# First-layer experts of an audio tower: scatter into four zeroed regions, store then add, in place of adding into one residual

### Which function is being tuned?

```python
h = conv1d(x) + bias                                   # 6000 tokens of 128
h = h + causal_attention(layernorm(h))
h = h + token_choice_experts(layernorm(h))             # first layer's experts
h = h + sigmoid_attention(layernorm(h))                # 8 heads
h = h + top1_experts(layernorm(h))

def token_choice_experts(x):                           # E=8, CAP=1024
    probs = softmax(x @ Wr, axis=0)                    # over the tokens
    vals, idx = top_k(probs.T, 1024)                   # 1024 tokens for each expert
    out_e = gelu(x[idx] @ W1 + b1) @ W2 + b2
    return zeros_like(x).at[idx].add(vals * out_e)     # a token may be chosen by several experts
```

### What does the change do?

Four regions in DRAM, each as large as the residual, are zeroed during the first stage: GpSimd clears one SBUF tile, and SyncE stores it 32 times. Experts 0 and 2 write region 0, 1 and 3 region 1, 4 and 6 region 2, 5 and 7 region 3. The first expert of a region stores its rows (bypass); the second adds to them, and waits for the first to have landed. SyncE loads the residual back into SBUF early in the expert stage, and VectorE adds 18 pieces to it there: all batches of regions 0 and 1, and the first two batches of region 2. The other 14 pieces (six batches of region 2, eight of region 3) are added in the second layer, ahead of the statistics of their batch. From the third expert on, the weights are loaded from ScalarE's queue in place of SyncE's.

```diff
+REGION_OF = (0, 1, 0, 1, 2, 3, 2, 3)
+REGIONS = max(REGION_OF) + 1
+LATE_RING = 4
+EARLY_BATCHES = 2
...
+def in_batch(rows, n):
+    return rows[n * SEQ:(n + 1) * SEQ, :].rearrange("(p i) d -> p i d", i=TILES)
+def completed(region):
+    return max(e for e in range(EXPERTS) if REGION_OF[e] == region)
+def early_pieces():
+    return [(r, n) for r in range(REGIONS - 2) for n in range(BATCH)] + [(REGIONS - 2, n) for n in range(EARLY_BATCHES)]
+def late_pieces():
+    return [(r, n) for n in range(BATCH) for r in range(REGIONS - 2, REGIONS) if (r, n) not in early_pieces()]
+def load_late_piece(sp, T, regions, piece):
+    r, n = late_pieces()[piece]
+    if piece >= LATE_RING:
+        sp.wait_ge(T.late_added, piece - LATE_RING + 1)
+    sp.dma_start(T.addend[piece % LATE_RING][:], in_batch(regions[r], n)).then_inc(T.addend_loaded[piece % LATE_RING], 16)
...
+            def fill_regions(b):
+                row = SEQ * b
+                for region in regions:
+                    sp.dma_start(region[bass.ds(row, SEQ), :].rearrange("(p i) d -> p (i d)", i=TILES), nothing[:])\
+                        .then_inc(regions_filled, 16)
...
                         load_x(sp, src)
+                    fill_regions(b + 1)
...
+            pool.memset(nothing[:], 0.0).then_inc(nothing_made, 1)
...
+        def load_weights(eng, e):
+            parity = e % 2
+            wait(eng, y_read, PER_EXPERT * (e - 1))
...
-            for r in range(RING):
-                sp.wait_ge(scattered[r], 64 * (GROUPS // RING))
-            load_residual(sp, T, h2_rows, 0, T.h3_loaded[0])
+            load_weights(sp, 0)
+            load_weights(sp, 1)
+            sp.wait_ge(y_read, 1)
+            for n in range(BATCH):
+                sp.dma_start(T.resid[:, n * TILES:(n + 1) * TILES, :], in_batch(h2_rows, n)).then_inc(resid_loaded, 16)
+            for piece, (r, n) in enumerate(PIECES):
+                if n == 0:
+                    wait_landed(completed(r))
+                wait(sp, added, piece - ADDENDS + 1)
+                sp.dma_start(addend[piece % ADDENDS][:], in_batch(regions[r], n)).then_inc(addend_loaded[piece % ADDENDS], 16)
+            wait_landed(EXPERTS - 1)
+            load_late_piece(sp, T, regions, 0)
...
-                if G and G % PER_EXPERT == 0:
-                    for last in range(G - PER_EXPERT, G):
-                        pool.wait_ge(scattered[last % RING], 64 * (last // RING + 1))
+                e = G // PER_EXPERT
+                adds = REGION_OF[e] in REGION_OF[:e]
+                if adds and G % PER_EXPERT == 0:
+                    before = max(n for n in range(e) if REGION_OF[n] == REGION_OF[e])
+                    for first in range(PER_EXPERT * before, PER_EXPERT * (before + 1)):
+                        pool.wait_ge(scattered[first % RING], 64 * (first // RING + 1))
                 pool.wait_ge(y_scaled, G + 1)
                 for i in range(GROUP):
                     pool.indirect_dma_start(
-                        out=h2_rows[:, :], out_offset=bass.IndirectOffsetOnAxis(ap=ids_out[:, G % RING, i:i + 1], axis=0),
-                        in_=ys[:, G % RING, i, :], in_offset=None, compute_op=ALU.add).then_inc(scattered[G % RING], 16)
+                        out=regions[REGION_OF[e]][:, :],
+                        out_offset=bass.IndirectOffsetOnAxis(ap=ids_out[:, G % RING, i:i + 1], axis=0),
+                        in_=ys[:, G % RING, i, :], in_offset=None,
+                        compute_op=ALU.add if adds else ALU.bypass).then_inc(scattered[G % RING], 16)
...
+                if G % PER_EXPERT == 1 and 2 <= G // PER_EXPERT + 1 < EXPERTS:
+                    load_weights(act, G // PER_EXPERT + 1)
...
+            def add(piece):
+                r, n = PIECES[piece]
+                batch = T.resid[:, n * TILES:(n + 1) * TILES, :]
+                if piece == 0:
+                    dve.wait_ge(resid_loaded, 16 * BATCH)
+                wait(dve, added, piece - BATCH + 1)
+                dve.wait_ge(addend_loaded[piece % ADDENDS], 16 * (piece // ADDENDS + 1))
+                dve.tensor_tensor(batch, batch, addend[piece % ADDENDS][:], ALU.add).then_inc(added, 1)
...
                     scale(G - LOOK_AHEAD)
+                for _ in range(ADDS_PER_GROUP):
+                    if piece < len(PIECES) and G >= PER_EXPERT * (completed(PIECES[piece][0]) + 1) + LOOK_AHEAD + 2:
+                        add(piece)
+                        piece += 1
+            for piece in range(piece, len(PIECES)):
+                add(piece)
+            dve.wait_ge(added, len(PIECES))
...
     def sync(sp):
-        load_residual(sp, T, h3_rows, 1, h3_loaded[1])
+        load_late_piece(sp, T, regions, 1)
...
-        for n in range(2, BATCH):
-            load_residual(sp, T, h3_rows, n, h3_loaded[2])
+        loaded = 2
+        def load_late(b):
+            nonlocal loaded
+            while loaded < len(LATE) and LATE[loaded][1] <= b:
+                load_late_piece(sp, T, regions, loaded)
+                loaded += 1
+        load_late(3)
...
+            load_late(b + 3)
...
         def prepare_stats(b):
+            batch = T.resid[:, TILES * b:TILES * (b + 1), :]
+            for piece, (_, n) in enumerate(LATE):
+                if n == b:
+                    dve.wait_ge(T.addend_loaded[piece % LATE_RING], 16 * (piece // LATE_RING + 1))
+                    dve.tensor_tensor(batch, batch, T.addend[piece % LATE_RING][:], ALU.add).then_inc(T.late_added, 1)
+                    dve.drain()
```

More of the change, by code:

```diff
@@ L74, in constants @@
     T.blanks_stored = ctx.enter_context(nc.semaphore("blanks_stored"))
-    T.h3_loaded = [ctx.enter_context(nc.semaphore(f"h3_loaded_{n}")) for n in range(3)]
-    return T
-def load_residual(sp, T, rows, n, semaphore):
-    sp.dma_start(T.resid[:, n * TILES:(n + 1) * TILES, :],
-                 rows[n * SEQ:(n + 1) * SEQ, :].rearrange("(p i) d -> p i d", i=TILES)).then_inc(semaphore, 16)
+    T.addend = [ctx.enter_context(nc.sbuf_tensor(f"addend_{n}", [TILE, TILES, D], F32)) for n in range(LATE_RING)]
+    T.addend_loaded = [ctx.enter_context(nc.semaphore(f"addend_loaded_{n}")) for n in range(LATE_RING)]
+    T.late_added = ctx.enter_context(nc.semaphore("late_added"))
+    return T
+def in_batch(rows, n):
[11 more added lines that the diff above has]
+    sp.dma_start(T.addend[piece % LATE_RING][:], in_batch(regions[r], n)).then_inc(T.addend_loaded[piece % LATE_RING], 16)
 def late_weights(nc, ctx, T):
@@ L153, in conv_and_causal_attention @@
 def conv_and_causal_attention(nc, T, x, conv_w, conv_b, wq, bq, wk, bk, wv, bv, gamma, beta, wr,
-                              h2_rows, x2_rows, logits_rows, a1, f1, moe_rows):
+                              h2_rows, x2_rows, logits_rows, regions, a1, f1, moe_rows):
     with ExitStack() as ctx:
@@ L211, in conv_and_causal_attention @@
         rs3 = sb("rs3", [TILE, TILES])
+        nothing = sb("nothing", [TILE, TILES * D])
         ps = ctx.enter_context(nc.psum_tensor("ps", [128, 8, 512], F32))
@@ L244, in conv_and_causal_attention @@
         x2_ready = sem("x2_ready")
+        nothing_made, regions_filled = sem("nothing_made"), sem("regions_filled")
         h2_stored, x2_stored, logits_stored = sem("h2_stored"), sem("x2_stored"), sem("logits_stored")
@@ L299, in step @@
                                  T.resid[:, bass.ds(tile, TILES), :]).then_inc(h2_stored, 16)
+            sp.wait_ge(nothing_made, 1)
             step(-1, True, False, False)
@@ L313, in _ @@
             sp.wait_ge(logits_stored, 16 * BATCH)
+            sp.wait_ge(regions_filled, 16 * REGIONS * BATCH)
         @block.tensor
@@ L890, in _, with experts_by_token_choice @@
             dve.drain()
-def experts_by_token_choice(nc, T, x2_rows, h2_rows, w1, b1, w2, b2):
+def experts_by_token_choice(nc, T, x2_rows, h2_rows, regions, w1, b1, w2, b2):
     GROUP = 4
@@ L903, in experts_by_token_choice @@
     PER_EXPERT = GROUPS // EXPERTS
+    ADDENDS = 8
+    ADDS_PER_GROUP = 3
+    PIECES = early_pieces()
     with ExitStack() as ctx:
@@ L924, in experts_by_token_choice @@
         ys = sb("c_ys", [128, RING, GROUP, D])
+        addend = [sb(f"c_addend_{n}", [TILE, TILES, D]) for n in range(ADDENDS)]
         ps = ctx.enter_context(nc.psum_tensor("c_ps", [128, 8, 512], F32))
@@ L939, in experts_by_token_choice @@
         y_done, y_read, y_scaled = sem("c_y_done"), sem("c_y_read"), sem("c_y_scaled")
+        resid_loaded = sem("c_resid_loaded")
+        addend_loaded = [sem(f"c_addend_loaded_{n}") for n in range(ADDENDS)]
+        added = sem("c_added")
         block = ctx.enter_context(nc.Block())
@@ L944, in wait, with wait_landed @@
                 eng.wait_ge(semaphore, value)
+        def load_weights(eng, e):
+            parity = e % 2
+            wait(eng, y_read, PER_EXPERT * (e - 1))
+            eng.dma_start(b1_sb[parity][:], b1[e]).then_inc(w_loaded[parity], 16)
+            eng.dma_start(w1_sb[parity][:], w1[e]).then_inc(w_loaded[parity], 16)
```

(38 more changed lines are left out.)

### Where does the old version spend its time?

The page is one execution under the profiler, slowest core; times in us unless marked ns, Lnnn a source line. Parts: engine busy times, 40 slices in busy tenths (PEclk is TensorE's granted clock), DMA queues, the critical chain, the costliest instruction groups (busy, mean ns, idle before and its releaser), DMA issues. The chain is left out here.

```text
span 1025.6 us, 28453 instructions
## 1 busy us (share of the span) xinstructions
PE 800.0 (78%) x10491; PEld 599.0 (58%) x10492; DVE 536.7 (52%) x2145; ACT 532.6 (52%) x1002; POOL 446.4 (44%) x442
## 2 busy tenths in 40 slices
PE   3989988885103897777623799999999999299996
PEld 3777777763001565545412467677677675189995
DVE  1476666676487454343105236666566553455553
ACT  1454454553000332222202699999999999156663
POOL 2112122222101788888862223664673655434443
PEclk9999999998555899898966799999999999689998
DMA  2281111111302243443332563364354361133331
GB/s 57 55 224 47 47 47 32 47 32 42 34 2 57 44 89 66 66 66 66 43 31 91 149 154 101 94 136 118 87 137 116 87 144 36 37 91 89 89 92 33
DMA packets 73174, 78.93 MB, mean 77 GB/s; under 512 B 19611, under 2 KB 61467, under 8 KB 73059
## 3 DMA queue, kind: packets, MB, share of 16 engines
q1 hardware_dynamic: 53251, 58.03, 22.5%
q0 software_dynamic: 19136, 17.96, 9.5%
q10 hardware_dynamic: 672, 1.34, 0.6%
HBM read 46.89 MB, written 30.83 MB: 76 GB/s over the span
## 5 line engine op out<-in xcount | busy, mean ns | idle before, releaser
L1434 ACT ACTIVATE d_weights<-d_ps 125x750 f32<-125x750 f32 x384 | 284.6, 794 | 31.9 <-PE d_ps L1269 21.4
L1269 PE MATMUL d_ps<-d_qs,d_ks 96*32 96x375 bf16 (+1 forms) x3072 | 195.6, 327 | 12.9 <-DMA d_qs<-split_q 12.1
L1361 PE MATMUL d_ps<-d_weights,d_v_wide 125*32 125x188 f32 (+2 forms) x2944 | 190.3, 330 | 0.6 <-issue 0.4
L1361 PEld LDWEIGHTS d_ps<-d_weights,d_v_wide 125*32 125x32 f32 x2944 | 93.4, 110 | 32.2 <-issue 1.5
L977 POOL DMA_INDIRECT residual_rows<-c_ys,c_ids_out x64 | 101.5, 1586 | 23.7 <-issue 20.7
L538 POOL TENSOR_TENSOR rs<-ve,minus_half 125x6 f32<-125x6 f32 x24 | 31.9, 1328 | 182.1 <-DVE ve L584 182.1
L1269 PEld LDWEIGHTS d_ps<-d_qs,d_ks 96*32 96x32 bf16 (+1 forms) x3072 | 75.4, 96 | 58.7 <-issue 20.0
L1503 POOL DMA_INDIRECT moe_rows<-d_rows,d_place x48 | 59.0, 1229 | 112.0 <-DVE d_place L1668 82.3
L966 POOL DMA_INDIRECT c_xs<-x_rows,c_ids x64 | 63.9, 999 | 80.6 <-DVE c_ids L1074 64.7
L1052 ACT ACTIVATE c_hT<-c_ps,c_b 128x512 f32<-128x512 f32 x64 | 44.0, 687 | 93.4 <-PE c_ps L1015 93.0
L1916 POOL DMA_INDIRECT out<-e_out,e_token x54 | 52.4, 971 | 74.8 <-DVE e_out L2019 74.5
(11 more groups left out here) (276 smaller groups left out, 1552.6 us busy)
## 6 DMA issues: line engine op xcount, KB each, us to landing
e_rows<-moe_rows SPq DMA_DIRECT2D x54, 128.5 KB, 2.1
split_k<-d_parts SPq DMA_DIRECT2D x8, 562.5 KB, 4.4
d_ks<-split_k SPq DMA_DIRECT2D x16, 281.2 KB
d_qs<-split_q SPq DMA_DIRECT2D x15, 281.2 KB
c_w<-L_ffn_W SPq DMA_DIRECT2D x16, 256.0 KB, 3.2
split_q<-d_parts SPq DMA_DIRECT2D x7, 562.5 KB, 3.6
xpad<-x SPq DMA_DIRECT2D x16, 187.5 KB, 3.2
x_rows<-x SPq DMA_DIRECT2D x8, 375.0 KB
```

The costliest lines, as they stand in the source:

```text
L1269: mm = pe.matmul(out[c:end], lhsT[:, c:end], rhs, tile_position=(0, c), **flags)
L1361: mm = pe.matmul(ps_ao[half][32 * j:32 * j + 32, columns], v_wide[:, i, GROUP_HEADS * g + j, :], weights[:, s % WEIGHT_RING, j, columns], ...
L1434: act.activation(weights[:, s % WEIGHT_RING, 2 * u:2 * u + 2, :], ps_scores[u], ACT.Sigmoid, scale=HEAD_D ** -0.5)\
```

### What were the times without the change?

| what | value |
|---|---|
| time, median of 3 runs | 1030.24 us (1028.18 to 1031.73) |
| profiled execution: its time, its span | 1027.46 us, 1025.6 us |
| granted TensorE clock, mean | 0.902 |
| PE busy | 800.0 us (78%) |
| DVE busy | 536.7 us (52%) |
| ACT busy | 532.6 us (52%) |
| POOL busy | 446.4 us (44%) |
| DMA packets | 73174, 78.93 MB |
| first scatter to last scatter of the expert stage (starts) | 349.9 to 534.0 us |
| DMA share by 40 slices, the first ten | 2281111111 (tenths) |
| ACT by 40 slices, the attention of the second layer | 699999999999 (tenths) |

### What was predicted before the run?

GpSimd's indirect transfers were taken to bound the first layer's expert stage. Stores save 19.8 us, the vanished pause 2.1, and additions ahead of the attention cost 2: 20 us gained, so 1010 us, range 1003 to 1020.

### Faster or slower?

New time over old: 0.9894, so faster.

The changed kernel takes 1018.51 us (median of 4 runs, 1017.98 to 1018.95) against 1029.21 us for the kernel before, measured beside it: ratio 0.9894, 95% interval 0.9871 to 0.9916. It is 10.7 us faster. The forecast was 20 us. The profiled executions differ by less, 9.1 us, since that of the kernel before was faster than each of its timed runs.

A forecast was written before the change was run, and what follows sets the result against it.

The forecast's parts named there:

- That GpSimd sets the pace of the expert stage, before and after: First layer's expert stage: GpSimd's indirect transfers bound the time, 12.7 us a group before; 10.2 in changed groups, still the limit.
- the 9.9 us for a group read before: Expert stage: TensorE's time per group while its first nine groups had their gathers ahead, below GpSimd's 10.2 us.
- A store saves 0.6 us, 19.8 us in all: Expert stage, groups 0 to 3 and 8 to 11: 32 scatters become stores at 0.97 us, against 1.59 for an add-scatter.
- The pause of 2.4 us before the last expert: GpSimd's wait, usually 0.3 us, goes because that expert now waits for one two places back; gain 2.1 us.
- 21.9 forecast: Expert stage on GpSimd: 19.8 us from the stores and 2.1 us from the pause before the last expert.
- Eighteen additions on an engine with spare time: Expert stage, VectorE: eighteen additions of 768 columns, about 1.0 us each, with no cost in the sum.
- The zero fills, priced at nothing: First stage: fills fall where the DMA share is about a tenth, with no cost in the sum.
- The opposite case named: 32 fills and region loads crowd x and row transfers: 0.8 us per fill, 26 us, giving 1036 us; slower 0.07.
- 2 us for the additions ahead of the attention: Of the late fourteen VectorE additions, two stand ahead of the attention's first batches, costing 2 us; twelve run beside saturated ScalarE.
- the range of 1003 to 1020: Whole kernel: predicted range in us around 1010; faster by over 0.3% given 0.89, within 0.3% 0.04.

### Why was the prediction right in its direction and its limit, and twice too large?

The main cause of the gain: GpSimd's issue of indirect transfers bounds the expert stage, and 32 of its 64 scatters became plain stores of 0.97 us in place of adds of 1.57 us. With all scatters adding again, and the rest of the change in place, the kernel took 1037.9 us, 19.4 us more than the changed kernel's 1018.5. That the gain was 10.7 us and not the 20 forecast has two main causes: zero fills that delayed one load of the first stage, and additions on VectorE that lengthened GpSimd's issues; the forecast had put both at nothing.

- **That GpSimd sets the pace of the expert stage, before and after: right.** In both traces it goes from one indirect issue to the next with 0.30 us between them, through nearly the whole stage. TensorE, at the 9.9 us for a group read before, did not become the limit at the 10.2 to 10.5 us that each of the first four groups of four stores and four gathers took.
- **A store saves 0.6 us, 19.8 us in all, priced by the last layer's scatter: right.** Same shape, same price: 0.97 us there, 0.95 to 1.00 us for undisturbed stores in the expert stage. Putting the adds back cost 19.6 us of the time from the first to the last scatter. The pause of 2.4 us before the last expert also went, as forecast. With 18 early additions of VectorE cut from 768 columns to 128 (which leaves sums out), the time from the first to the last scatter shrank from 184.2 to 161.9 us, 22.3 us, against 21.9 forecast.
- **"Eighteen additions on an engine with spare time", priced at nothing: wrong, by 4.4 us.** The step asked whether VectorE had time, and not what its work does to GpSimd. While VectorE adds two SBUF tensors, a gather or store that they cover takes 1.41 to 1.49 us to issue on GpSimd where it else takes 0.94 to 0.99. With the columns cut from 768 to 128 the time from the first to the last scatter fell from 166.3 to 161.9 us, all loads and waits left in place, and the 128 issues together became 4.35 us shorter. The Trainium skill (SBUF — State Buffer, section "Who interferes with whom") says that a VectorE instruction with two SBUF inputs contends with a GpSimd instruction that reads SBUF. The issues stretched by the additions agree with it; a multiplication of two SBUF tiles, one a repeated column, left the gather that it covered at 0.96 us, so what in an addition holds an issue back is not shown. The same section tells of a probe in which such additions did not hold up transfers issued by GpSimd; here they did, by about half a microsecond for each overlapped issue, and the measurement decides.
- **The zero fills, priced at nothing since the first stage's DMA share is about a tenth: wrong, by 5.2 us in the profiled run.** The mean share of a stage says nothing on the order in one queue. From 43 to 66 us SyncE's queue already carried the second layer's weights and blanks before the change, and one slice in the page before shows a DMA share of 8 tenths. Four fills issued ahead of them delayed one batch's x rows by 14 us, TensorE waited 4.0 us, and the 20 matmuls behind the wait took 1.5 us more at a granted clock of 0.58. With the same fills moved to gaps of the same queue the kernel took 1010.5 us, 18.8 us less than the kernel before, and no wait for x rows was left.
- **The opposite case named, fills crowding the x and row transfers for 26 us at 0.8 us each, was the right mechanism at the wrong size.** It struck once, not at each fill. No row shows 0.8 us for a fill; what was to be read was the one crowded slice. With 16 fills put late in the first stage instead, VectorE waited 17.9 us for a row store behind them and the kernel took 1031.1 us, so the case was a real one.
- **2 us for the additions ahead of the attention: about right in size, not isolated.** From the last scatter to the end the changed kernel lost 0.5 + 1.6 = 2.1 us; with the same additions and the fills moved it lost 0.8 us. No run took these additions out.

In the two profiled executions the sum closes. The forecast of 20 us, less 5.8 us up to the first gather (5.2 of them by the fills), 1.0 us between the first gather and the first scatter and 4.4 us by the additions, leaves 8.8 us; their spans differ by 9.1. The 1.0 us was a granted TensorE clock that rose from 0.50 to 1.00 about 2 us later, counted from the first gather. That the measured 1018.5 us still lies in the range of 1003 to 1020 was in part luck: the range had no term for these losses, and they stopped at about half of the gain. With the fills in the gaps and the small additions, which leave sums out, the kernel took 1007.5 us, 21.8 us under the kernel before.

Left open: why the issues of the weights behind the fills lengthened, why the granted clock rose later, and what moves the first gather from run to run (328.26 and 326.35 us in two runs with the same first stage). The weights' move to ScalarE's queue was not tested alone.

### What carries over to other kernels?

An indirect store on GpSimd can cost much less to issue than an indirect add (here 0.97 against 1.57 us); where GpSimd's issues bound a stage, that difference times the count is the gain, and another scatter of the same shape in the kernel gives the price. Work put "under" a bound stage on another engine is not free if it can slow the bounding engine, so look in the trace for rows of the bounding engine that are stretched while the other one works. Transfers added to a queue are priced at its fullest moment: find which latency-bound load stands behind them there, and place them in a gap.

### What did the runs show of the hardware that was not expected?

- VectorE's additions of two SBUF tensors (0.95 us for 125 x 768) lengthen the indirect gathers and stores that they cover on GpSimd, from between 0.94 and 0.99 us to between 1.41 and 1.49 us.
- A wait of 4.0 us on TensorE was followed by a stretch at a granted clock of 0.58, so that the 20 matmuls behind it took 3.98 us in place of 2.45; after a wait of 2.4 us in another run the clock stayed at 1.00 and they took 2.42.
- Placing 12 MB of zero stores in the same queue at three different sets of places gave 1010.5, 1018.5 and 1031.1 us.
